# Attention blocks of a transformer kernel: two alternating PSUM banks for transposes and P V, one P V burst per query tile, and output projections of both heads in one fill

## The diff under test

The banks `tb` and `ob` now take turns for one numbered sequence of fills: both transposes of a unit, and after every second unit one P V burst of a whole query tile (16 products, 128 queries each). `pt` is laid out as four buffers of one query tile. The two transposes of a unit follow each other, ahead of the scores. The output projection of four row tiles is one fill for both heads, which alternate and write to `mcb` and `mab`; VectorE adds both from there. The first projection of the next block moves one unit later. The core of the diff:

```diff
-A_T, A_QKV = 4, 6
+A_T, A_QKV = 5, 7
 A_AT = {A_T: 0, A_T + 1: 1, **{A_QKV + i: 2 + i for i in range(A_FILLS - 2)}}
 
-C_ORDER = [("wo", 0, 0, 0), ("wo", 0, 1, 1), ("tx", 0, 0, 3), ("wo", 1, 0, 4), ("wo", 1, 1, 5), ("w1", 0, 0, 5),
+C_ORDER = [("wo", 0, 0, 0), ("tx", 0, 0, 3), ("wo", 1, 0, 4), ("w1", 0, 0, 5),
            ("w1", 0, 1, 6), ("w1", 0, 2, 7), ("w1", 0, 3, 8), ("tx", 1, 0, 9), ("w2", 0, 0, 10),
            ("w1", 1, 0, 11), ("w1", 1, 1, 12), ("w1", 1, 2, 13), ("w1", 1, 3, 14), ("w2", 1, 0, 15)]
-C_LATE = [("w2", 0, 0), ("w2", 1, 0), ("wo", 1, 0), ("tx", 0, 0)]
+C_LATE = [("w2", 0, 0), ("w2", 1, 0), ("tx", 0, 0)]
...
-TAIL_AT = {0: 0, 1: 1, 4: 2, 5: 3, 6: 4, 7: 5, 8: 6, 9: 7, 10: 8, 11: 9, 12: 10, 13: 11, 14: 12, 15: 13, 16: 14, 18: 15}
+TAIL_AT = {0: 0, 4: 1, 5: 2, 7: 3, 8: 4, 9: 5, 10: 6, 11: 7, 12: 8, 13: 9, 14: 10, 15: 11, 16: 12, 18: 13}
 TWO_CBANKS = max(TAIL_AT) // STAGES + 1
 POOL_LOWS = MTILES * STAGES - 2
+PV_TILES = BLOCKS * TILES
+PV_BUFS = 4
+BLOCK_FILLS = 2 * UNITS + TILES
+
+
+def t_fill(n, u, half):
+
+    return BLOCK_FILLS * n + 2 * u + half + (u + 1) // 2 - (1 if (n, u) > (0, 0) else 0)
+
+
+def o_fill(n, t):
+
+    return BLOCK_FILLS * BLOCKS - 1 if n * TILES + t == PV_TILES - 1 else BLOCK_FILLS * n + 5 * (t + 1) + 1
...
-        pt = [sb(f"pt{i}", [P, HEADS, TILES, QCOLS]) for i in range(2)]
+        pt = [sb(f"pt{i}", [P, 2, HEADS, TILES, P]) for i in range(2)]
...
+        def pvbank(fill):
+
+            return (tb, ob)[fill % 2]
+
+        def ptile(n, t):
+
+            i = (TILES * n + t) % PV_BUFS
+            return pt[i // 2][:, i % 2]
...
                 h, unit = u % HEADS, UNITS * n + u
                 if fill == 0:
                     pe.wait_ge(exp_done, unit + 1)
-                after(pe, pt_done, 2 * unit + fill)
+                k = t_fill(n, u, fill)
+                after(pe, pv_drained, k - 1)
                 for i in range(4):
                     kt = 4 * fill + i
-                    last = nc.tensor.transpose(tb[:, i * P:(i + 1) * P], prob[h][:, kt * P:(kt + 1) * P], ident[:])
-                last.then_inc(t_filled, 1)
-
-            def attend(n, par, q, r):
-
-                if r == 0:
-                    pe.wait_ge(pt_done, 2 * (UNITS * n + 4 * (q + 1)))
+                    last = nc.tensor.transpose(pvbank(k)[:, i * P:(i + 1) * P], prob[h][:, kt * P:(kt + 1) * P], ident[:])
+                last.then_inc(pv_filled, 1)
...
+            def attend(n, par, t):
+
+                k = o_fill(n, t)
+                pe.wait_ge(pv_drained, max(k - 1, t_fill(n, 2 * t + 1, 1) + 1))
+                if t == 0:
                     pe.wait_ge(proj_drained, A_FILLS * (n + 1))
-                    after(pe, o_drained, QUARTERS * n + q)
-                for kt in (2 * r, 2 * r + 1):
+                for kt in range(TILES):
                     for h in range(HEADS):
-                        last = nc.tensor.matmul(ob[h * DH:(h + 1) * DH, 0:QCOLS], v[par][:, kt, h * DH:(h + 1) * DH],
-                                                pt[q % 2][:, h, kt, :], start=kt == 0, stop=kt == TILES - 1)
-                if r == 3:
-                    last.then_inc(o_ready, 1)
+                        last = nc.tensor.matmul(pvbank(k)[h * DH:(h + 1) * DH, 0:P], v[par][:, kt, h * DH:(h + 1) * DH],
+                                                ptile(n, t)[:, h, kt, :], start=kt == 0, stop=kt == TILES - 1)
...
+                if i == 0:
+                    after(pe, wo_drained, 2 * (n - 1))
...
-                    if c == 0:
-                        pe.wait_ge(o_drained, QUARTERS * n + 2 * half + 2)
-                        pe.wait_ge(wo_loaded, 16 * (n // BATCH + 1))
+                    pe.wait_ge(pv_drained, o_fill(n, 4 * half + 3) + 1)
+                    pe.wait_ge(wo_loaded, 16 * (n // BATCH + 1))
+                    if n < BLOCKS - 1:
+                        pe.wait_ge(proj_drained, A_FILLS * (n + 2))
+                    else:
+                        pe.wait_ge(m_read, 3 + 2 * half)
+                    after(pe, wo_drained, 2 * n + half)
                     for t in range(HT):
                         c0 = half * HALF + t * P
-                        last = nc.tensor.matmul(mcb[:, t * P:(t + 1) * P], att[c * DH:(c + 1) * DH, c0:c0 + P],
-                                                wo[c * DH:(c + 1) * DH, :], start=True, stop=True)
+                        for h in range(HEADS):
+                            last = nc.tensor.matmul((mcb, mab)[h][:, t * P:(t + 1) * P], att[h * DH:(h + 1) * DH, c0:c0 + P],
+                                                    wo[h * DH:(h + 1) * DH, :], start=True, stop=True)
...
                     transpose_probs(n, u, 0)
+                    transpose_probs(n, u, 1)
                     if u + 2 < UNITS:
                         scores(n, par, u + 2)
                     elif has_a:
@@ -419,11 +452,10 @@
                     early = [i for i in items[:1] if i not in C_LATE]
                     for item in early:
                         stage_c(n - 1, *item)
-                    transpose_probs(n, u, 1)
-                    if u >= 4:
-                        attend(n, par, u // 4 - 1, u % 4)
-                    elif has_c:
-                        attend(n - 1, 1 - par, QUARTERS - 1, u)
+                    if u >= 2 and u % 2 == 0:
+                        attend(n, par, u // 2 - 1)
+                    elif u == 0 and has_c:
+                        attend(n - 1, 1 - par, TILES - 1)
...
             def copy_probs(n, u, fill):
-                h, qt, q, unit = u % HEADS, u // HEADS, u // 4, UNITS * n + u
-                act.wait_ge(t_filled, 2 * unit + fill + 1)
-                if u % 4 == 0 and fill == 0:
-                    after(act, o_ready, QUARTERS * n + q - 1)
-                nc.scalar.copy(pt[q % 2][:, h, 4 * fill:4 * fill + 4, (qt % 2) * P:(qt % 2 + 1) * P],
-                               tb[:].rearrange("p (k c) -> p k c", c=P)).then_inc(pt_done, 1)
+                h, k = u % HEADS, t_fill(n, u, fill)
+                act.wait_ge(pv_filled, k + 1)
+                nc.scalar.copy(ptile(n, u // HEADS)[:, h, 4 * fill:4 * fill + 4, :],
+                               pvbank(k)[:].rearrange("p (k c) -> p k c", c=P)).then_inc(pv_drained, 1)
 
             def exps(n, par, u):
                 h, unit = u % HEADS, UNITS * n + u
                 act.wait_ge(max_done, unit + 1)
-                after(act, t_filled, 2 * (unit - 1))
+                if unit >= 2:
+                    act.wait_ge(pv_filled, t_fill((unit - 2) // UNITS, (unit - 2) % UNITS, 1) + 1)
...
+            def copy_attention(n, t):
+                act.wait_ge(pv_filled, o_fill(n, t) + 1)
+                after(act, mlp_filled, C_FILLS * (n - 1) + C_IDX["wo", t // 4, 0] + 1)
+                nc.scalar.copy(att[:, t * P:(t + 1) * P], pvbank(o_fill(n, t))[:, 0:P]).then_inc(pv_drained, 1)
...
+                    if u >= 3 and u % 2 == 1:
+                        copy_attention(n, u // 2 - 1)
+                    elif u == 1 and has_c:
+                        copy_attention(n - 1, TILES - 1)
                     copy_probs(n, u, 0)
...
+            def attention_out(n, par, half):
+
+                dve.wait_ge(mlp_filled, C_FILLS * n + C_IDX["wo", half, 0] + 1)
                 dve.wait_ge(rinv_done, 2 * n + half + 1)
-                for i in range(HT):
-                    u = HEADS * (half * HT + i) + h
-                    cols = xcols(n, half * HT + i, 1)
-                    last = nc.vector.scalar_tensor_tensor(x[:, cols], mcb[:, i * P:(i + 1) * P], rinv[:, par, u:u + 1], x[:, cols],
-                                                          ALU.mult, ALU.add)
-                last.then_inc(mlp_drained, 1)
+                for h, (bank, drained) in enumerate(((mcb, mlp_drained), (mab, wo_drained))):
+                    if h == 1:
+                        dve.wait_ge(mlp_drained, C_FILLS * n + C_IDX["wo", half, 0] + 1)
+                    for i in range(HT):
+                        u = HEADS * (half * HT + i) + h
+                        cols = xcols(n, half * HT + i, 1)
+                        last = nc.vector.scalar_tensor_tensor(x[:, cols], bank[:, i * P:(i + 1) * P], rinv[:, par, u:u + 1],
+                                                              x[:, cols], ALU.mult, ALU.add)
+                    last.then_inc(drained, 1)
...
+                    if has_c and u in (0, 4):
+                        attention_out(n - 1, 1 - par, u // 4)
...
```

More of the change, by code:

```diff
@@ L25 @@
 UNITS = TILES * HEADS
-QUARTERS = 4
-QCOLS = SEQ // QUARTERS
 CHUNKS = HID // P
@@ L133, in program @@
         combt = [sb(f"combt{i}", [P, MT], F32R) for i in range(2)]
-        spare = [pt[i][:].rearrange("p h k c -> p (h k c)") for i in range(2)]
+        spare = [pt[i][:].rearrange("p b h k c -> p (b h k c)") for i in range(2)]
         sg, gu = ([spare[0][:, (2 * k + i) * MT:(2 * k + i + 1) * MT] for i in range(2)] for k in range(2))
@@ L169, in program @@
```

(54 more changed lines are left out.)

## The program it belongs to

```python
xl = _ln(x, ln1_g, ln1_b)
q, k, v = (xl @ wq + bq), (xl @ wk + bk), (xl @ wv + bv)      # two heads of 64
...                                                          # rotary, q / sqrt(64)
probs = softmax(einsum('bqhd,bkhd->bhqk', q, k), axis=-1)
att = einsum('bhqk,bkhd->bqhd', probs, v).reshape(b_, s_, h_)
x = x + att @ wo
xl2 = _ln(x, ln2_g, ln2_b)
hid = xl2 @ w1 + b1
x = x + (hid * sigmoid(1.702 * hid)) @ w2
```

## The kernel as it stood

| what | value |
| --- | --- |
| time, median of 3 runs (lowest to highest) | 828.05 us (826.81 to 829.17) |
| the profiled execution: time, span | 828.48 us, 826.7 us |
| mean granted TensorE clock | 0.987 of full speed |
| TensorE matmul busy | 776.9 us, 94% of the span |
| VectorE busy | 567.5 us, 69% |
| ScalarE busy | 518.4 us, 63% |
| probability transposes (line 311) | 1,024 instructions, 161.0 us |
| P V (line 322) | 1,024 instructions of 256 columns, 138.1 us |
| scores (line 300) | 512 instructions, 152.4 us |
| from 305 to 380 us, 75 us: TensorE, VectorE, ScalarE busy | 74.86, 47.73, 53.49 us |

### One profiled run, no edit

The page is one execution under the profiler, slowest core; times in us unless marked ns, Lnnn a source line. Parts: engine busy times, 40 slices in busy tenths (PEclk is TensorE's granted clock), DMA queues, the critical chain, the costliest instruction groups (busy, mean ns, idle before and its releaser), DMA issues.

```text
span 826.7 us, 13306 instructions
## 1 busy us (share of the span) xinstructions
PE 776.9 (94%) x4712; PEld 578.2 (70%) x4712; DVE 567.5 (69%) x1355; ACT 518.4 (63%) x938; POOL 182.8 (22%) x204
## 2 busy tenths in 40 slices
PE   5499999999999999999999999999989998989896
PEld 2366677776777777677777767767766786768674
DVE  4466666587476657747665774766599789998885
ACT  2377686768658666865866686587546544545452
POOL 1010100010010001001000100010244467666675
PEclk9699999999999999999999999999999999999999
DMA  4906005002400500230050035000000000000000
GB/s 124 285 3 153 1 4 134 19 1 67 101 1 5 135 16 5 66 88 26 7 135 14 1 70 161 1 14 1 13 1 0 1 26 27 13 14 26 14 13 27
DMA packets 19874, 37.47 MB, mean 45 GB/s; under 512 B 3040, under 2 KB 3680, under 8 KB 19680
## 3 DMA queue, kind: packets, MB, share of 16 engines
q1 hardware_dynamic: 19808, 36.61, 17.0%
HBM read 9.34 MB, written 2.10 MB: 14 GB/s over the span
## 4 chain that ended last, share of the span: by engine, by line
PE 79%; DVE 11%; ACT 3%; issue 3%; DMA 1%; POOL 1%; SPq 0%; POOLq 0%; DVEq 0%; ACTq 0%
PE ob L322 15%; PE tb L311 15%; PE sc L300 13%; PE mcb L376 7%; PE sc L443 6%; PE mcb L370 5%; PE mcb L358 4%; PE mab L342 3%; DVE pt L897 2%; PE mab L346 2%; PE ob L480 1%; PE ob L483 1%; PE ob L481 1%; PE tb L468 1%; PE mcb L363 1%
## 5 line engine op out<-in xcount | busy, mean ns | idle before, releaser
L699 DVE TENSOR_REDUCE nmax<-sc 128x1 f32<-128x1024 f32 x128 | 156.7, 1224 | 135.4 <-PE sc L300 134.7
L539 ACT COPY pt<-tb 128x512 f32<-128x512 f32 x256 | 151.1, 590 | 142.7 <-PE tb L311 142.0
L311 PE MATMUL tb<-ident,prob 128*128 128x128 f32 x1024 | 161.0, 280 | 5.1 <-ACT pt L539 4.2
L300 PE MATMUL sc<-kst,qst 128*128 128x512 f32 x512 | 152.4, 420 | 9.2 <-DMA qst<-parts 9.2
L311 PEld LDWEIGHTS tb<-ident,prob 128*128 128x128 f32 x1024 | 115.8, 141 | 60.5 <-issue 37.8
L546 ACT ACTIVATE prob<-sc,nmax 128x1024 f32<-128x1024 f32 x128 | 144.9, 1132 | 8.5 <-DVE nmax L699 8.5
L322 PE MATMUL ob<-pt,v 128*64 128x256 f32 x1024 | 138.1, 391 | 1.2 <-ACT att L552 0.4
L1138 POOL TENSOR_SCALAR ve<-mv 128x4 f32<-128x4 f32 x48 | 14.2, 295 | 524.5 <-DVE mv L709 341.3
L300 PEld LDWEIGHTS sc<-kst,qst 128*128 128x128 f32 x512 | 88.4, 193 | 20.9 <-DMA qst<-parts 9.4
L322 PEld LDWEIGHTS ob<-pt,v 128*64 128x64 f32 x1024 | 62.9, 136 | 41.2 <-issue 22.6
L443 PE MATMUL sc<-kst,qst 128*128 128x512 f32 x256 | 80.7, 397 | 0.0
(11 more groups left out here) (140 smaller groups left out, 1107.6 us busy)
## 6 DMA issues: line engine op xcount, KB each, us to landing
qst<-parts SPq DMA_DIRECT2D x64, 256.0 KB, 4.2
kst<-parts SPq DMA_DIRECT2D x64, 128.0 KB, 2.4
xn<-x_in SPq DMA_DIRECT2D x8, 256.0 KB, 2.9
out<-pt SPq DMA_DIRECT2D x8, 256.0 KB, 2.0
x<-x_in SPq DMA_DIRECT2D x3, 512.0 KB, 6.2
cw<-c_w SPq DMA_DIRECT2D x2, 515.0 KB, 5.2
tab<-tables SPq DMA_DIRECT2D x1, 1024.0 KB, 7.2
tab<-moe_w SPq DMA_DIRECT2D x2, 512.0 KB, 5.6
```

The source lines that it names most:

```text
L300: last = nc.tensor.matmul(sc[h][:, kh * HALF:(kh + 1) * HALF], qst[par][h][:, low, qt * P:(qt + 1) * P], kst[par][h][:, kh * HALF:(kh + 1) ...
L311: last = nc.tensor.transpose(tb[:, i * P:(i + 1) * P], prob[h][:, kt * P:(kt + 1) * P], ident[:])
L539: nc.scalar.copy(pt[q % 2][:, h, 4 * fill:4 * fill + 4, (qt % 2) * P:(qt % 2 + 1) * P], tb[:].rearrange("p (k c) -> p k c", c=P)).then_inc ...
L699: nc.vector.tensor_reduce(nmax[:, u % 4:u % 4 + 1], sc[h][:], AX.X, ALU.max, negate=True).then_inc(max_done, 1)
```

## On the chip

Run time stayed within half a per cent, down by 0.33%.

| | before | after |
| --- | --- | --- |
| time, median (lowest to highest), 13 runs each | 826.82 us (826.39 to 829.17) | 824.32 us (822.63 to 826.63) |
| ratio after / before, 95% interval | | 0.9967 (0.9955 to 0.998) |
| span of the profiled execution | 826.7 us | 821.4 us |
| TensorE matmul busy | 776.9 us | 745.3 us |
| TensorE not busy (span less busy) | 49.8 us | 76.1 us |

The account below looks back on a forecast made before the run. TensorE was taken to bound the attention blocks. P V -11, output projection -10 and new waits +11 sum to -10 us, perhaps half of that again from transposes no longer waiting for their only bank: 816 us, range 801 to 836.

Parts of the forecast that it names:

- P V in one burst: P V per query tile: one burst of 32 128-column instructions, about 2.15 us instead of 2.32, saves 11 us over 64 tiles.
- The strongest counter-case: P V: weight loads or issue lag, 0.085 us an instruction instead of 0.059, 53 us more, about 869 us; chance of slower 0.24.
- Output projection: Attention blocks: sixteen instructions in alternating row halves take 1.3 to 1.9 us instead of 2.2, two layout exits fewer; saves 10 us.
- Units without a burst are too short for ScalarE: Attention units without P V: 1.8 us on TensorE against at least 2.2 for ScalarE; some 8 us lost with hand-overs.
- The second transpose waits for the attention copy's bank: Within a unit: the second transpose waits until the attention copy empties its bank, adding 3 us.
- A transpose no longer waits for its only bank: Transposes in attention: no wait for a single bank, possibly saving half of the 10 us again.
- projections and the MLP would fill the other units: Attention units without a burst: projections and MLP fill most, except about two per block and more in the first block.
- new waits: Attention blocks: 11 us added, some 8 for units without a burst and 3 for the second transpose.

## Looking back

### Why the prediction was right about the direction and wrong about the size

Forecast was 816 us, 10 to 12 us less than before; measured were 824.32 against 826.82 us, a quarter of that. The main cause of the small gain is one wait. The change moved the next block's projection and its statistics one unit later, while GpSimd still handled them first; so GpSimd left the finished statistics of the MLP norm lying (for 3.6 us in the block at 314 us), and TensorE waited 15.7 us for the normalised rows, against 0.7 before: 15.1 us of it in six blocks, 2.4 to 2.8 us each. Behind the two longest of these waits TensorE's granted clock also fell from 1.00 to 0.50 for about 3.5 us, which cost 2.5 us more. With nothing but GpSimd's two calls exchanged, the changed kernel took 807.1 us; with VectorE's statistics moved back one unit instead, it took 806.21 us. In both, that wait is 0.6 to 0.7 us. So the new banks, bursts and fills were worth some 21 us, and the order of two calls took most of that back. That VectorE itself was too full, or that the time would be lost at the next hand-over anyway, is refuted by the same two runs: VectorE's work is the same, and no other wait grew by more than 1 us.

- **P V in one burst: right, and under-estimated.** The forecast was one burst per query tile: 1.89 us for 32 instructions of 128 columns, with both halves of the columns running together, and 2.15 us with entry and exit. The trace shows 1.90, and 0.15 for the exit behind it; no entry cost shows. Saved: 2.32 - 2.05 = 0.27 us for each of 64 tiles, 17 us, where 11 had been forecast. The strongest counter-case, 0.085 us an instruction (a price that no row of the kernel before gives) and a slower kernel, did not occur. The Trainium skill, "TensorEngine Tiling (Array Packing)", Key Properties, says that tiles can load weights and multiply in parallel; the traces agree, with 0.059 us for an instruction of 128 columns in column halves where the full-width ones take 3.81 / 32 = 0.119. The same section of the Trainium skill says that a change of tiling mode drains the engine; with this the 0.59 us of the transposes behind a burst agree, beside 0.44 us elsewhere. No such step shows where a burst begins, or between the row halves of the output projection and the column halves of P V: there the measured 1.09 and 1.90 us decide.
- **Output projection: right, mis-sized.** Forecast were 1.3 to 1.9 us for sixteen instructions, measured 1.09, the same as eight took before: the alternating row halves run in pairs, 0.068 us an instruction. And the fill now runs straight into the P V burst, while before each group had an exit behind it. Per block that is 4 x (1.09 + 0.15) - 2 x 1.09 = 2.8 us; over the seven blocks inside the attention part about 19 us, where 10 had been forecast.
- **Units without a burst are too short for ScalarE: right in kind, too large.** The forecast was 8 us lost waiting for exponentials, more of it in the first block. The trace has 5.9 us over the kernel, where the kernel before had 0.8: 0.4 us about once a block, and 2.2 us of it before 50 us, in the first block.
- **The second transpose waits for the attention copy's bank: hardly.** 3 us forecast, 0.2 us measured, and 0.9 us with GpSimd's two calls exchanged.
- **A transpose no longer waits for its only bank: about right.** This was to bring up to 5 us, of which the forecast took 2. Transposes of the kernel before waited 4.2 us for ScalarE's copies, those of the changed kernel 0.2.
- **The step that failed: that projections and the MLP would fill the other units without a wait of their own.** It treated every wait as ScalarE against TensorE inside one unit. The forecast of 11 us for new waits held nothing for the hand-over of the MLP norm, a chain over VectorE and GpSimd, from VectorE's row maximum at 311.8 us to the first MLP transposes at 320.5: 8.7 us. Before, TensorE had 8.6 us of work from the same row maximum to these transposes, three P V quarters and a second output projection among it, and VectorE's part was done 1.5 us ahead of them; the change leaves TensorE 5.9 us of work. Some 2.9 us of the chain was GpSimd serving the other norm first, which the diff gave away (`A_T` moves, GpSimd's list stays): with the two calls exchanged, the normalised rows are done 5.6 us after the maximum and TensorE waits for none of it. The other new wait, 5.6 us for the last gated activations ahead of the second MLP product, was missed in the same way: the unit before that product has lost its share of P V. The traces bear this out: all seven waits (0.7 us each, the last 1.2) stand ahead of the block's second product, in a unit without a burst; the first product still follows a P V burst and never waits. Before, both followed a share of P V and neither waited. No run gave that unit its work back, so the cause is argued, not tried.

The sum as it came out: TensorE busy 31.6 us less (forecast 21), idle 26.3 us more (forecast 11), together 5.3 us of the profiled span, where the medians differ by 2.5. The savings by rows, 17 + 19, are some 4 us above the 31.6; where these went the runs do not settle. The saving was forecast 10.6 us too low and the waiting 15.3 us too low. The two errors largely cancel, so it is luck that the forecast landed as close as it did. With GpSimd's calls exchanged the idle time is 60.7 - 49.8 = 10.9 us above the kernel before, the 11 that were forecast; that is luck too, as 5.6 us of it is the wait for the gated activations, which the forecast did not have.

The shift alone is enough to bring the wait: the kernel before, with only the projections and their statistics one unit later, took 838.76 us against 828.1, with 8.8 us of waiting for the normalised rows, and 830.1 with GpSimd's order turned as well. So the moved statistics, not the new banks or bursts, brought the wait. That it is 15.7 us in the changed kernel follows from the work left to TensorE: in the shifted old kernel the chain from the row maximum takes 9.8 us and TensorE has 8.6 us of work beside it, a wait of 1.2; in the changed one the chain takes 8.7 us and the work 5.9, with a wait of 0.4 for an exponential and one of 2.4 for the rows.

### What to carry to other kernels

When a change moves an item of the schedule, follow every engine that serves it, the nearly idle ones too: an engine that is busy for 5.4 us of 75, as GpSimd is in the attention part, can hold the critical chain, if it keeps a fixed order and the order in which its inputs become ready has turned. When the bounding engine gets faster, list the chains over other engines that its work used to cover, and set their length against the work that is left there. And a gain that vanishes is looked for in the view of waits first: one line named the loss, and exchanging two calls gave 17 us back.

### What the runs showed of the hardware

- Float32 matmul instructions of 128 columns in column halves issue every 0.059 us (32 in 1.90 us), and those in alternating row halves every 0.068 us (16 in 1.09 us), against 0.112 to 0.119 us at full width (32 in 3.57 to 3.81 us). Doubling the number of instructions at half the length cost nothing here: the products of a query tile took 2 x 1.01 us before and 1.90 us after.
- The transposes behind a burst of the 64-column layout take 0.15 us more than others, and those behind the output projection before did too (0.59 us); going from one of the two half layouts to the other showed no such step.
- GpSimd's raising of 128x4 values to a power takes 1.04 us and the addition ahead of it 0.23, so one norm's turn is 1.3 us. In the kernel before with only the projections and statistics moved, two norms in the wrong order made TensorE wait 1.2 to 1.6 us in a block; where TensorE had less work beside the chain, 2.4 us.
- Behind two idle stretches of TensorE of 2.80 us the granted clock fell from 1.00 to 0.50 for about 3.5 us (1.27 us lost each time); behind four of 2.37 to 2.38 us, in the same places of other blocks, it stayed at 1.00. Whether the length of the stretch made the difference was not tried. The other executions of the changed kernel have mean granted clocks from 0.981 (826.42 to 826.63 us) to 0.987 (822.63 to 823.65 us).
